# Loading m rows by parity and completing them on GpSimd, with four shifts in the order of work

## The edit

Row pieces of TensorE's first stage are ten steps apart, not twelve. In the first stage ln comes behind both of ScalarE's H copies. The last image rows are loaded in eight pieces inside the loop. In the second stage the rows of m are loaded by parity: even rows into 64 partitions, odd rows into the other 64, five rows for four pairs, in three transfers for each batch; GpSimd then copies the rows that a second pair needs within their own 64 partitions, after its fifth and seventh stores of a step, for the step three ahead. TensorE waits for these copies. The ln and exp of 1/sigma come one tile sooner on ScalarE, the variance is read and the Newton steps are done at other places of VectorE's order, and ScalarE does the last clips.

```diff
-LAGS = 12
+LAGS = 10
...
-MPAD = L + 2
+MPAD = L + 3
+MSLOT = [0, 2, 1, 3]
+MLOADS = 3
...
-                f[0, :, pair, g], f[1, :, pair, g] = -a, -b
+                f[pair % 2, :, pair, g], f[1 - pair % 2, :, pair, g] = -a, -b
...
+    m_parity = m_dram.rearrange("i (r t) n -> i t r n", t=2)
...
-            def load_tail(r):
-
-                sp.dma_start(x_last[r * TIMG:(r + 1) * TIMG], x_tail[:, :, H - TROWS + r, :]).then_inc(tail_in, 16)
+                sp.dma_start(m_dram[:, L + 1, :], zero_row[:]).then_inc(pads_out, 16)
+
+            def load_tail(g):
+
+                sp.dma_start(x_last[:, bass.ds(g, 1), :], x_tail[:, bass.ds(g, 1), H - TROWS:, :].rearrange(
+                    "i g r w -> r i (g w)")).then_inc(tail_in, 16)
...
-                if i > 2 * XB + 1:
-                    load_tail(i - 2 * XB - 2)
-            with sp.Fori(4, NIMG // XB) as p:
+            with sp.Fori(4, 4 + NIMG // TIMG) as p:
+                for k in range(XB):
+                    image(p, k)
+                load_tail(p - 4)
+            with sp.Fori(4 + NIMG // TIMG, NIMG // XB) as p:
...
-                for s in range(2):
-                    src = m_dram[b * C:(b + 1) * C, bass.ds(RG * step + s, RG), :]
-                    sp.dma_start(m_rows[s * C:(s + 1) * C, u, b], src).then_inc(mr_landed[u][b], 16)
...
+                for half, slot, n, at in ((0, 0, 2, 0), (0, 3, 1, 2), (1, 0, 2, 0)):
+                    sp.dma_start(m_rows[half * C:(half + 1) * C, u, b, slot:slot + n],
+                                 m_parity[b * C:(b + 1) * C, half, bass.ds(RG // 2 * step + at, n), :]
+                                 ).then_inc(mr_landed[u][b], 16)
...
-            def step(n, u):
+            def twice(trip, u, b):
+
+                pool.wait_ge(mr_landed[u][b], 16 * MLOADS * trip + 16 * MLOADS)
+                pool.sem_inc(m_seen, 1)
+                nc.gpsimd.tensor_copy(m_rows[0:C, u, b, 2], m_rows[0:C, u, b, 1]).then_inc(m_twice, 1)
+                nc.gpsimd.tensor_copy(m_rows[C:P, u, b, 2:4], m_rows[C:P, u, b, 0:2]).then_inc(m_twice, 1)
+
+            def step(n, u, ahead=None):
                 for j in range(TPS):
                     store_z(n, u, j)
-
-            step(0, 0)
-            step(1, 1)
-            with pool.Fori(1, TRIPS) as p:
+                    if ahead is not None and j in (4, 6):
+                        twice(ahead, 1 - u, j // 2 - 2)
+
+            for n in range(3):
+                for b in range(B):
+                    twice(n // 2, n % 2, b)
+            step(0, 0, 1)
+            step(1, 1, 2)
+            with pool.Fori(1, TRIPS - 1) as p:
                 for u in range(2):
-                    step(2 * p + u, u)
+                    step(2 * p + u, u, p + 1 + u)
+            for u in range(2):
+                step(STEPS - 3 + u, u)
             step(STEPS - 1, 0)
...
-                    pe.wait_ge(mr_landed[u][b], 2 * 16 * p + 2 * 16)
+                    pe.wait_ge(m_twice, 8 * p + 4 * u + 2 * b + 2)
...
-                                                    m_rows[:, u, b, r + t, low:low + MB],
+                                                    m_rows[:, u, b, MSLOT[r + t], low:low + MB],
...
-                if two:
-                    log(*ago(i4, s, 2))
                 if after:
                     copy_h(*ahead, 3)
                 if two:
+                    log(*ago(i4, s, 2))
                     exp(*ago(i4, s, 2))
...
-            for s in range(XB - 2, XB):
-                squares(last, s)
-                log(last, s)
-                exp(last, s)
             for i in range(NTAIL):
+                squares(last, XB - 2 + i)
                 for blk in range(2):
                     copy_sd(last + 1, i, blk)
+                log(last, XB - 2 + i)
+                exp(last, XB - 2 + i)
+            for i in range(NTAIL):
                 squares(last + 1, i)
                 log(last + 1, i)
                 exp(last + 1, i)
...
-                    if k % TPS == 2 and not (first and k == 2):
-                        first_rsqrt(2 * p + k // TPS - 1, 1 - k // TPS, first)
+                        if t % TPS == 0 and not (first and t == 0):
+                            first_rsqrt(2 * p + t // TPS - 1, 1 - t // TPS, first)
...
+            for k in range(TPS - LAG, TPS):
+                act.wait_ge(norm_done, 2 * TPS * TRIPS + k + 1)
+                nc.scalar.activation(z_tile(k), z_tile(k), ACT.Relu, bias=lnb_col[:]
+                                     ).then_inc(relu_done[k % TPS // RG], 16)
...
-                        read_variance(n, 1 - u, first)
+                        newton(n, 0)
+                        newton(n, 1)
                     if stats and at == 4:
                         split_r(n, 1 - u, 0)
+                        split_r(n, 1 - u, 1)
                     if k >= LAG:
                         normalise(p, k - LAG)
                     elif not first:
                         normalise(p - 1, k - LAG + 2 * TPS)
-                    if stats and at == 2:
-                        newton(n, 0)
-                        newton(n, 1)
-                    if stats and at == 3:
-                        newton(n, 2)
-                    if stats and at == 4:
-                        split_r(n, 1 - u, 1)
                     if at == 1 and not last:
                         row_weights_of(p + u, 1 - u, first and u == 0)
                     if k >= LAG:
                         relu(p, k - LAG)
                     elif not first:
                         relu(p - 1, k - LAG + 2 * TPS)
+                    if stats and at == 1:
+                        read_variance(n, 1 - u, first)
+                    if stats and at == 3:
+                        newton(n, 2)
...
-                relu(TRIPS, k)
```

More of the change, by code:

```diff
@@ L273, in build @@
         z_stored = [[[sem(f"z_stored{g}{b}{i}") for i in range(2)] for b in range(B)] for g in range(2)]
+        m_twice = sem("m_twice")
+        m_seen = sem("m_seen")
         wr_done = sem("wr_done")
@@ L349, in clear_pads @@
                 sp.dma_start(m_dram[:, 0, :], zero_row[:]).then_inc(pads_out, 16)
-                sp.dma_start(m_dram[:, MPAD - 1, :], zero_row[:]).then_inc(pads_out, 16)
-            def load_tail(r):
-                sp.dma_start(x_last[r * TIMG:(r + 1) * TIMG], x_tail[:, :, H - TROWS + r, :]).then_inc(tail_in, 16)
+                sp.dma_start(m_dram[:, L + 1, :], zero_row[:]).then_inc(pads_out, 16)
+            def load_tail(g):
+                sp.dma_start(x_last[:, bass.ds(g, 1), :], x_tail[:, bass.ds(g, 1), H - TROWS:, :].rearrange(
+                    "i g r w -> r i (g w)")).then_inc(tail_in, 16)
             def store_m(i, u):
@@ L618, in w_tail @@
                     last.then_inc(w_done, 1)
-            pe.wait_ge(tail_in, 16 * (TROWS + 1))
+            pe.wait_ge(tail_in, 16 * (NIMG // TIMG + 1))
             for i in range(NTAIL):
```

## The computation

```python
aW, dW = _dwt_last(x)
_, u_LH = _dwt_axis(aW, -2)
u_HL, _ = _dwt_axis(dW, -2)
gm = jnp.sqrt(u_LH ** 2 + u_HL ** 2 + 1e-08)
g = 1.0 / (1.0 + gm ** 2 / _K ** 2)
up = lambda t: jax.image.resize(t, (B, C, H, W), method='linear')
u_k = x + up(g * u_LH) + up(g * u_HL)
y = jnp.einsum('bchw,oc->bohw', u_k, conv_w) + conv_b[None, :, None, None]
t = jnp.moveaxis(y, 1, -1)
mu = jnp.mean(t, axis=-1, keepdims=True)
var = jnp.mean((t - mu) ** 2, axis=-1, keepdims=True)
t = (t - mu) / jnp.sqrt(var + _LN_EPS) * ln_w + ln_b
return jnp.moveaxis(jax.nn.relu(t), -1, 1)
```

## Baseline

| | |
|---|---|
| time, median of 3 runs | 1953.88 us (1953.27 to 1964.02) |
| time of the profiled execution | 1960.61 us |
| span of the profiled execution | 1958.9 us |
| busy: PE, DVE, ACT, POOL | 90%, 70%, 71%, 30% of the span |
| DMA, mean over the span | 263 GB/s |
| granted TensorE clock, mean | 0.97 of full speed |

### Profiler output for the unedited kernel

The page is one execution under the profiler, slowest core; times in us unless marked ns, Lnnn a source line. Parts: engine busy times, 40 slices in busy tenths (PEclk is TensorE's granted clock), DMA queues, the critical chain, the costliest instruction groups (busy, mean ns, idle before and its releaser), DMA issues.

```text
span 1958.9 us, 131540 instructions
## 1 busy us (share of the span) xinstructions
PE 1763.1 (90%) x53696; PEld 1330.7 (68%) x53696; DVE 1373.8 (70%) x2804; ACT 1391.2 (71%) x2341; POOL 583.6 (30%) x1054
## 2 busy tenths in 40 slices
PE   6778888888888868999999999999999999999993
PEld 6778888888888866566666666666666666666661
DVE  2668888888888832677776777777777677677775
ACT  3668888888888836667677667767767767777671
POOL 0000000000000000445544544544544554454455
PEclk8899999999999968999999999999999999999996
DMA  5898888888888847899999999999999999999974
GB/s 185 195 239 262 264 268 262 260 264 262 268 262 262 260 118 177 262 292 293 288 286 295 289 286 289 297 285 290 289 294 281 296 289 284 287 293 289 295 226 121
DMA packets 285566, 514.44 MB, mean 263 GB/s; under 512 B 36568, under 2 KB 200792, under 8 KB 285528
## 3 DMA queue, kind: packets, MB, share of 16 engines
q1 hardware_dynamic: 235320, 377.40, 64.7%
q0 software_dynamic: 50208, 136.52, 21.3%
HBM read 343.11 MB, written 170.66 MB: 262 GB/s over the span
## 4 chain that ended last, share of the span: by engine, by line
PE 35%; DMA 23%; issue 20%; DVE 14%; ACT 3%; POOL 2%; POOLq 1%; DVEq 1%; SPq 0%; ACTq 0%
DMA out_dram<-z 20%; PE banks L512 14%; PE banks L523 6%; PE banks L641 4%; PE banks L662 3%; PE banks L687 3%; DVE z L1062 3%; DVE z L1008 3%; PE banks L672 3%; DVE z L912 2%; DMA y<-in_x_dram 2%; PE banks L705 2%; DVE resid L919 2%; POOL out_dram L462 2%; ACT x_rows L749 2%
## 5 line engine op out<-in xcount | busy, mean ns | idle before, releaser
L462 POOL DMA_DIRECT2D out_dram<-z x1038 | 577.4, 557 | 634.2 <-DVE z L1008 345.5
L512 PE MATMUL banks<-bands,y 64*64 64x70 f32 x16384 | 524.9, 224 | 98.5 <-ACT x_rows L749 44.7
L512 PEld LDWEIGHTS banks<-bands,y 64*64 64x64 f32 x16384 | 490.5, 135 | 124.7 <-issue 118.3
L523 PE MATMUL banks<-sums,x_rows 64*64 64x70 f32 x16384 | 529.5, 224 | 4.3 <-issue 4.3
L1062 DVE TENSOR_TENSOR z<-banks,y 128x512 f32<-128x512 f32 x520 | 357.4, 687 | 244.5 <-ACT y L846 107.3
L523 PEld LDWEIGHTS banks<-sums,x_rows 64*64 64x64 f32 x16384 | 488.1, 135 | 7.0 <-issue 6.9
L846 ACT ACTIVATE y<-banks,b_scaled,lnw_col 128x512 f32<-128x512 f32 x520 | 409.8, 788 | 0.0
L836 ACT COPY q_sb<-banks 128x384 f32<-128x384 f32 x260 | 124.6, 479 | 354.6 <-PE banks L641 354.6
L672 PEld LDWEIGHTS banks<-up_w,q_sb 64*64 64x64 f32 x10400 | 267.9, 133 | 144.6 <-issue 144.6
L842 ACT ACTIVATE y_sq<-banks,b_cent 128x512 f32<-128x512 f32 x520 | 361.3, 695 | 1.4 <-PE banks L672 0.6
L641 PE MATMUL banks<-w_rows,m_rows 128*64 128x128 f32 x5200 | 343.5, 279 | 13.7 <-DVE w_rows L1001 13.7
(11 more groups left out here) (39 smaller groups left out, 1242.8 us busy)
## 6 DMA issues: line engine op xcount, KB each, us to landing
x_rows<-in_x_dram SPq DMA_DIRECT2D x526, 256.0 KB, 5.9
out_dram<-z POOLq DMA_DIRECT2D x1038, 128.0 KB, 5.6
y<-in_x_dram SPq DMA_DIRECT2D x256, 512.0 KB, 4.6
m_rows<-m_scratch SPq DMA_DIRECT2D x260, 259.0 KB, 4.5
m_scratch<-m_out SPq DMA_DIRECT2D x128, 259.0 KB, 4.2
sums<-in_bands_dram SPq DMA_DIRECT2D x1, 536.0 KB, 9.0
x_rows<-in_spread_dram SPq DMA_DIRECT2D x1, 512.0 KB
m_scratch<-m_out POOLq DMA_DIRECT2D x12, 32.4 KB, 4.1
```

The lines of the kernel that those rows point to most:

```text
L462: pool.dma_start(out[b, :, bass.ds(low + g, 1), :].rearrange("c h w -> c (h w)"), z[g * C:(g + 1) * C, u if r >= 0 else 1 - u, t, :]).then ...
L512: last = nc.tensor.matmul(h_bank(q)[HB * c:HB * c + HB, :, HB * k + at:HB * k + at + n], x_in[rows, s, k, P * q + HB * c:P * q + HB * c + HB],
L523: last = nc.tensor.matmul(w_bank(v)[HB * c:HB * c + HB, :, HB * (k // 2) + at:HB * (k // 2) + at + QW], hfilt[rows, s % 2, q, 1 - f, P * b ...
```

## A guess before measuring

Past about 790 us the prediction took TensorE to bound the kernel. From 1954 us, +99 for the steps, -34 for the first stage and -5 for the tail gave 2014, about 2010 us, range 1955 to 2055.

## Measured

Change in run time: +4.9%.

The changed kernel takes 2052.88 us (median of 4 runs, 2044.52 to 2056.81) against 1954.61 us before (4 runs): a ratio of 1.0486, 95% interval 1.0439 to 1.0534.

What follows compares the result with a forecast made beforehand.

Steps and rivals of the forecast that it cites:

- Main cause: Second stage: TensorE waits each step for m-row copies that GpSimd reaches late, behind seven stores; roughly 2.25 us a step.
- The cost of a step: Second stage: a step goes from 18.09 to 19.7 us, +1.6 us x 62 = +99 us.
- The variance wait: Second stage: reading the variance bank before the next q copy and earlier ln remove TensorE's wait, about 42 us.
- The first stage: First stage: ScalarE's H copies before ln give back about two thirds of 50 us over 128 images, -34 us.
- The shorter tail: End of the kernel: a shorter tail gives -5 us.
- Fewer m rows: Second stage: loading fewer m rows doesn't repay the new link, as DMA doesn't set the pace; no separate size.
- the forecast's other side: Second stage: copies come in time, only savings remain, 1954 - 42 - 34 - 5 = 1873 us; faster by over 1%: 0.22.

## Afterwards

### Why the prediction was right, and where its sizes were off

The direction was right, the time lay at the upper end of the range (2052.9 us, forecast 2010, 1955 to 2055), and the reason given is the one that the runs show. That the time stayed inside the range is in part luck, as two terms were wrong in opposite directions.

**Main cause: right.** The forecast said that TensorE would wait in each step for copies that GpSimd reaches only behind seven stores, for about 2.25 us. The trace shows a wait of 2.28 us in nearly every step. With the m rows loaded and used as before and all else changed the kernel took 1858.1 us, so this part costs 195 us. With parity loads and copies kept, and only the first pair of copies moved from behind the fifth store pair to behind the first, it took 1873.1 us: 180 of the 195 us are the place of the copies in GpSimd's queue. Its parts were near, too: forecast were a start of the copies 0.85 us after TensorE wants them and 1.4 us of copying; in a step of the changed kernel's trace they start 0.98 us late (at 1004.75 us, where TensorE stands still from 1003.77), take 1.08 us, and TensorE follows 0.22 us later.

**The cost of a step: mis-sized.** The forecast had a step of 19.7 us and +99 us for the steps; the mean step was 20.75 us and the 64 steps lost 170.5 us. It had counted the wait alone. Without the m part a step takes 17.58 us, and 17.58 + 2.28 = 19.86 us, which is what the quickest of the steps with a wait took (19.88 us). The missing 0.89 us is two things. Behind 29 of 60 waits TensorE's granted clock fell to half, 1.2 GHz, and the 20 matmuls behind such a wait took up to 2.40 us instead of 1.31: with the wait filled by matmuls that nothing reads the step fell to 20.05 us, so this is 0.70 us a step, 45 us. The other 0.2 us go with three pauses of GpSimd between two stores, of 2.93, 3.06 and 3.15 us, which cost nothing with GpSimd off the path (with the m rows as before and all else changed, no step took more than 18.0 us in spite of eight such pauses) and now hold up TensorE: 5.10, 5.05 and 5.11 us of waiting behind them. GpSimd pauses more often than that: in every kernel measured here it stops for 1.9 to 3.8 us before its 129th store of output rows and before every 121st store from there on, so the pauses follow the number of stores and not the new copies. Only the three that fell among the seven stores between GpSimd's wait for a relu and the first copies cost time. What makes GpSimd pause stays open.

The Trainium skill, "TensorE: Matmul & The Clock Gate", section "What's actually happening", says that the clock follows how busy the array has been of late. The trace agrees: the granted clock was 0.95 with the empty wait and 0.99 with the filled one, between 1200 and 1800 us.

**The variance wait: right.** The forecast took off 42 us for reading the variance before the copy of q and taking ln sooner. That wait fell from 41.1 to 3.2 us over the run, and with the m rows as before a step takes 17.58 us instead of 18.08, 32 us over 64 steps.

**The first stage: mis-sized.** The forecast gave -34 us, as two thirds of TensorE's waits for ScalarE's copies; the stage ended 71 us sooner. It priced one part, ln behind both copies, and that part came near: from 200 to 600 us an image took 5.00 us before and 4.67 with ln moved and the row pieces still twelve apart, 0.33 us less, or 42 us over 128 images. Row pieces ten apart, with ln unmoved, give 0.26 us, and both together 0.42 (54 us), for they shorten the same wait. Most of the rest, about 15 us, was gained within the first 20 images; in the first 135 us TensorE's waits for the images' loads fell from 24.7 to 12.9 us. It may come from the last image rows, which are now loaded later; no run tested that alone, so it stays open. The shorter tail, forecast at -5 us, measured -3.3 us from the last ln to the end.

**Fewer m rows: right.** The forecast said that loading five rows instead of eight would not repay the link, as DMA does not set the pace. With all eight loaded, at a DMA share of 0.96 and 295 GB/s, the kernel was 15 us faster than with five and early copies.

The two wrong sizes point opposite ways: the steps lost 71 us more than forecast, the first stage saved 37 us more. That they half cancelled is luck. With the first stage saving only the 34 us forecast, the kernel would have taken about 2090 us, outside the range. Luck, too, is the forecast's other side, 1873 us if the copies came in time: the kernel with early copies took 1873.1 us, but its steps saved 15 us where 42 were forecast, and its first stage 70 us where 34 were.

### What to carry to other kernels

When work moves to an engine that is "30% busy", don't read its share; read at what moment of the step its queue reaches that work, and when the consumer wants it. Here moving the first of two pairs of copies four store pairs forward in the same queue was worth 180 us. A wait of the engine that sets the pace costs more than its length when the clock falls behind it; price it by the steps with the slow matmuls, too. And where two edits shorten the same wait, undoing one at a time understates both.

### What the runs showed of the hardware

With TensorE idle for 2.28 us in each step of 20 us, its granted clock dropped from 2.4 to 1.2 GHz behind about every third of these waits in the regular stretches, and behind 29 of 60 in all. On average over all steps the drop cost a third as much again as the wait: 0.70 us a step beside 2.28.

GpSimd copies and some VectorE instructions slow each other where they overlap in SBUF. With early copies, the copy of 64x518 took 0.69 us on average (71 copies) where it met VectorE's relu of 128x512, and 1.02 us (28 copies) where it met VectorE's product of two tensors in SBUF as well, against 0.62 us alone. The relus that met a copy took 0.68 us on average and at most 0.88, against 0.49; the product that met it in the case shown took 0.80, against 0.68. Beside a VectorE product that reads one input from PSUM and one from SBUF the copy took 0.62 us still (31 copies of the changed kernel). The Trainium skill, "GPSIMD Engine Reference", section "Key points", says that GpSimd shares its SBUF interfaces with VectorE and names contention with VectorE instructions that have two SBUF inputs or work in a mode of two ports. The product of two SBUF tensors (0.80 instead of 0.68 us) and the unhindered copy beside PSUM (0.62 us) agree; which mode the relu was in, no run here shows.

GpSimd, issuing 128 KB stores, paused 1.9 to 3.8 us before every 121st of them, at the same stores in all seven kernels, the first before the 129th, though 121 stores took about 137 us before and 159 us after the change.
